# A pre-norm decoder layer on one core: second batch projected early, a written-out tail, and the value bias moved behind Wo

**Profile.** One profiled execution on the slowest core, in us unless ns is written; L12 is line 12 of the kernel. 1 busy time (PEld: TensorE's weight loads), 2 busy tenths in 40 slices (PEclk: granted clock), 3 DMA queues, 4 the chain that ended last, 5 costly groups with the idle time before them and its releaser, 6 DMA issues.

```text
span 295.1 us, 5409 instructions
## 1 busy us (share of the span) xinstructions
PE 253.1 (86%) x2088; PEld 178.9 (61%) x2088; DVE 197.4 (67%) x442; ACT 157.4 (53%) x263; POOL 85.1 (29%) x96
## 2 busy tenths in 40 slices
PE   0777787899899999999999999875989688979894
PEld 0665656666677878868768777643756445534442
DVE  3425648678887997988987987897399342426312
ACT  2331243566657567567557566654664751665360
POOL 7982555604024073023120020022137040004000
PEclk9998796899999999999999999999799997999999
DMA  6890269321130220320230230000000000022004
GB/s 186 178 306 16 107 198 251 110 110 49 66 111 10 107 111 8 109 109 9 109 111 7 109 111 4 0 4 2 0 2 1 2 0 1 0 73 71 0 0 142
DMA packets 17036, 21.41 MB, mean 73 GB/s; under 512 B 3427, under 2 KB 10659, under 8 KB 17011
## 3 DMA queue, kind: packets, MB, share of 16 engines
q1 hardware_dynamic: 16147, 20.15, 21.2%
q10 hardware_dynamic: 864, 0.92, 1.0%
HBM read 5.96 MB, written 2.10 MB: 27 GB/s over the span
## 4 chain that ended last, share of the span: by engine, by line
PE 65%; DVE 18%; ACT 8%; issue 5%; DMA 2%; ACTq 1%; SPq 0%; POOL 0%; DVEq 0%
PE bank L752 21%; PE bank L816 7%; PE mx L789 7%; DVE smax L382 5%; PE bank L930 5%; PE sc L803 4%; PE bank L847 2%; PE bank L758 2%; PE mx L919 2%; PE sc L840 2%; PE bank L876 2%; PE sc L919 2%; DVE stats L344 2%; DMA probs<-in_wv 2%; PE bank L940 2%
## 5 line engine op out<-in xcount | busy, mean ns | idle before, releaser
L382 DVE TENSOR_REDUCE smax<-mx 128x4 f32<-128x1024 f32 x64 | 77.9, 1216 | 14.7 <-PE mx L789 14.2
L602 ACT ACTIVATE probs<-sc 128x1024 f32<-128x1024 f32 x64 | 65.5, 1023 | 41.6 <-PE sc L803 40.8
L262 POOL TENSOR_TENSOR var_eps<-mv,eps 128x2 f32<-128x2 f32 (+1 forms) x20 | 4.0, 201 | 175.8 <-DVE mv L349 175.5
L789 PE MATMUL mx<-ks,qs 64*128 64x256 f32 x256 | 33.3, 339 | 11.5 <-DVE smax L382 11.2
L789 PEld LDWEIGHTS mx<-ks,qs 64*128 64x128 f32 x256 | 19.9, 192 | 25.7 <-DVE smax L382 14.4
L816 PE MATMUL bank<-probs,v 128*32 128x256 f32 x512 | 35.0, 392 | 0.0
L803 PE MATMUL sc<-qs,ks 64*128 64x256 f32 x256 | 27.3, 291 | 0.6 <-ACT probs L602 0.6
L803 PEld LDWEIGHTS sc<-qs,ks 64*128 64x128 f32 x256 | 20.4, 192 | 3.0 <-issue 1.4
L816 PEld LDWEIGHTS bank<-probs,v 128*32 128x32 f32 x512 | 13.6, 111 | 10.9 <-issue 2.7
L930 PE MATMUL bank<-probs,u_sb 128*64 128x512 f32 x64 | 17.6, 641 | 0.7 <-ACT probs L653 0.7
L271 POOL TENSOR_SCALAR xn<-xres,mv,rstd 128x256 f32<-128x256 f32 x14 | 17.1, 1226 | 0.7
(11 more groups left out here) (157 smaller groups left out, 618.5 us busy)
## 6 DMA issues: line engine op xcount, KB each, us to landing
qs<-q_h SPq DMA_DIRECT2D x16, 256.0 KB
ks<-k_h SPq DMA_DIRECT2D x14, 256.0 KB, 2.5
qs<-q_l SPq DMA_DIRECT2D x8, 256.0 KB
out_y<-xres SPq DMA_DIRECT2D x8, 256.0 KB, 2.2
ks<-k_l SPq DMA_DIRECT2D x7, 256.0 KB, 2.4
xres<-in_x SPq DMA_DIRECT2D x1, 1280.0 KB, 6.8
cbuf<-in_ctx SPq DMA_DIRECT2D x1, 960.0 KB, 11.5
xres<-in_x SPq DMA_DIRECT2D x3, 256.0 KB, 3.1
```

The lines of the kernel that those rows point to most:

```text
L382: dve.tensor_reduce(smax[:, c, :, :, i].rearrange("p t j -> p j t"), mx[:, :].rearrange("p (j t n) -> p j t n", j=2, t=NT), AX.X, ALU.max) ...
L602: act.activation(probs[g % 2][:, p % 2 * 2:p % 2 * 2 + 2], sc[:, :].rearrange("p (j t n) -> p j t n", j=2, t=NT), ACT.Exp, scale=SCALE).th ...
L789: last = pe.matmul(chunks(j)[:, t], qs[b % 3][rows, i, c, t * P:(t + 1) * P], ks[b % 3][rows, i, c], start=True, stop=True, tile_position= ...
```

**Old kernel.**

| | before |
|---|---|
| median of 3 runs | 297.19 us (295.71 to 301.74) |
| the profiled execution, its own time | 296.87 us |
| its span | 295.1 us |
| PE busy | 253.1 us (86%) |
| DVE busy | 197.4 us (67%) |
| ACT busy | 157.4 us (53%) |
| POOL busy | 85.1 us (29%) |
| chain that ended last | PE 65%, DVE 18%, ACT 8%, issue 5%, DMA 2% |

**Task.**

```python
def attn(x):                      # x: (8, 256, 256), 16 heads of 16
    q, k, v = (heads(x @ W.T + b) for W, b in ((Wq, bq), (Wk, bk), (Wv, bv)))
    return unheads(softmax(q @ k.T / 4) @ v) @ Wo.T + bo

def xattn(x, ctx, mask):          # ctx: (8, 120, 256)
    Up, Uq = relu(x @ U_w.T), D_param * relu(ctx @ U_w.T)
    return softmax(where(mask, -inf, Up @ Uq.T)) @ ctx

def ffn(x):                       # 256 -> 64 -> 1024 -> 64 -> 256
    return (gelu(x @ U1 @ V1 + b1) @ U2) @ V2 + b2

x = x + attn(layernorm(x))
x = x + xattn(layernorm(x), ctx, mask)
x = x + ffn(layernorm(x))
```

**Change tried.**

- Batches 0 and 1: step one becomes a prologue. Batch 0 is projected and stacked; then batch 1 is normalised, transposed and has its queries and values projected, and half of the context is transposed, before the first maxima. Batch 1's key projection and the context keys follow in slots of step two. TensorE begins with 20 and later 8 transposes of the identity whose results nobody reads.
- Batch 0's maxima alternate between `mx` and `sc`.
- Values: ScalarE copies them out of PSUM (it was VectorE, with an add of `bv`). As the weights of a softmax sum to one, `bv` goes through Wo once and is added to `bo`, in step three, by two matmuls.
- From step ten on each engine's order is written out; the second rank buffer, the banks of the hidden tiles (`HIDDEN`) and of the rank sums (`RANKS`) and the halves of the FFN's output are set one by one.
- `wo`, `uw` are split one step later, and the key stack of batch 0 is issued by SyncE in place of ScalarE.

The diff, cut to its core, in the order VectorE, ScalarE, TensorE, with the begin and the end of the order from step ten on:

```diff
-        rank2 = probs[1][:, 0].rearrange("p t s -> p (t s)")
+        rank2 = [probs[1][:, i].rearrange("p t s -> p (t s)") for i in range(2)]
+        RANKS = (4, 4, 4, 6)
+        HIDDEN = (1, 0, 1, 0, 0, 1, 0, 1, 0, 0, 1, 0, 1, 0, 1, 0)
...
             def maximum(b, p):
                 dve.wait_ge(max_ps, HP * b + p + 1)
                 c, i = divmod(p, PC)
-                dve.tensor_reduce(smax[...], mx[...], AX.X, ALU.max).then_inc(max_out, 1)
+                scored = sc if b == 0 and p % 2 else mx
+                dve.tensor_reduce(smax[...], scored[...], AX.X, ALU.max).then_inc(max_out, 1)
-                dve.tensor_tensor(vsb[b % 3][:, :, :, 0:DH], bank[t].rearrange(...), bv[...], ALU.add).then_inc(v_ok, 1)
+                    if s == 2 and p == 4:
+                        dve.wait_ge(bias_ps, 1)
+                        dve.wait_ge(w_in["attention"], 16 * LOADS["attention"])
+                        dve.tensor_tensor(bo[:], bo[:], bank[7][:, 0:D], ALU.add).then_inc(bias_ok, 1)
...
+            def values(b, t):
+                if b < 3:
+                    act.wait_ge(v_init, b + 1)
+                act.wait_ge(ps["v"], b + 1)
+                act.activation(vsb[b % 3][:, :, :, 0:DH], bank[t].rearrange(...), ACT.Copy).then_inc(v_ok, 1)
...
         def max_scores(b, p):
...
-                wait(pe, max_out, HP * b + p)
+                wait(pe, max_out, HP * b + p if b > 0 else p - 1)
-                        last = pe.matmul(chunks(j)[:, t], ...)
+                        last = pe.matmul(chunks(j if b > 0 or p % 2 == 0 else 2 + j)[:, t], ...)
...
+            def warm(n):
+                for _ in range(n):
+                    pe.transpose(bank[4][:, 0:P], ident[:], ident[:])
+
+            warm(20)
             x_turned(0)
-            for s in range(STEPS):
+            warm(8)
+            pe.wait_ge(xT_l, 1)
+            pe.wait_ge(w_low["wq"], 1)
+            project_rows(5, "wq", xT).then_inc(ps["q"], 1)
+            pe.wait_ge(w_low["wk"], 1)
+            project_rows(7, "wk", xT).then_inc(ps["k"], 1)
+            pe.wait_ge(w_low["wv"], 1)
+            project_tokens(6, "wv", xT).then_inc(ps["v"], 1)
+            x_turned(1)
+            pe.wait_ge(low_ok["k"], NC)
+            context_turned(0, (4, 7))
+            pe.wait_ge(xT_l, 2)
+            project_rows(5, "wq", xT).then_inc(ps["q"], 1)
+            pe.wait_ge(v_ok, 1)
+            project_tokens(6, "wv", xT).then_inc(ps["v"], 1)
+            for s in range(1, STEPS - 1):
                 project, mid, late, post, prev = batches(s)
+                if s == 1:
+                    project = None
...
+                    if s == 1:
+                        if p == 0:
+                            pe.wait_ge(low_ok["q"], 2 * NC)
+                            project_rows(5, "wk", xT).then_inc(ps["k"], 1)
+                        if p in (1, 2):
+                            context_keys(0, p - 1, (4, 7))
+                        if p == 3:
+                            pe.wait_ge(uq_relu, NC)
+                            context_turned(1, (4, 7))
+                        if p in (5, 6):
+                            context_keys(1, p - 5, (4, 7))
...
+                    if s == 2 and p == 3:
+                        pe.wait_ge(bv_ok, 1)
+                        pe.wait_ge(w_in["wo"], 16)
+                        pe.wait_ge(mT_ok[1], 1)
+                        for c in range(NC):
+                            last = pe.matmul(bank[7][:, 0:D], bv_wide[:, c], weights["wo"][0][:, c], start=c == 0, stop=c == NC - 1)
+                        last.then_inc(bias_ps, 1)
...
+            scores(LAST, 0)
+            max_turned(LAST, 1, 0)
+            attend(LAST - 1, NG - 1)
+            post_xs(LAST - 2, 5)
+            scores(LAST, 1)
+            pe.wait_ge(mT_ok[1], B)
+            attention_turned(LAST - 1, (6, 7))
+            scores(LAST, 2)
+            attend(LAST, 0)
+            pe.wait_ge(att_ok, NT * LAST - 1)
+            post_attT(LAST - 1, 6)
+            pe.wait_ge(xs_max, LAST - 1)
+            post_xpT(LAST - 2, 5)
+            scores(LAST, 3)
+            post_proj(LAST - 1, 6)
+            scores(LAST, 4)
+            attend(LAST, 1)
+            post_pv(LAST - 2, 5)
+            scores(LAST, 5)
+            ffn_turned(0, (0, 1))
+            scores(LAST, 6)
+            attend(LAST, 2)
+            scores(LAST, 7)
+            pe.wait_ge(att_ok, NT * LAST)
+            low_rank(0, 7)
+            attend(LAST, 3)
+            post_x1T(LAST - 1, 6)
...
+            hidden(15)
+            rank(14)
+            pe.wait_ge(y_ok, 3)
+            ffn_out(2, 0, 7)
             rank(15)
-            ffn_out(3)
+            ffn_out(2, 1, 5)
+            ffn_out(3, 0, 4)
+            ffn_out(3, 1, 2)
```

More of the change, by code:

```diff
@@ L79, in decoder_layer @@
         minus_half, eps_sb = sb("minus_half", [P, FT]), sb("eps", [P, FT])
+        var_eps = [sb(f"var_eps{i}", [P, FT]) for i in range(3)]
         xres = sb("xres", [P, B, NT, D])
@@ L204, in _ @@
             sp.dma_start(cbuf[:], io["ctx"].rearrange("b s d -> s b d")).then_inc(w_in["ctx"], 16)
+            sp.wait_ge(rows_ok, 2)
+            for n in "qk":
+                for level in range(2):
+                    stack(0, n, level)
+            sp.wait_ge(rows_ok, 3)
+            for level in range(2):
+                stack(1, "q", level)
             for s in range(STEPS):
@@ L208, in _ @@
                     place_max(late, 1)
-                if project is not None:
+                if s == 1:
+                    sp.wait_ge(rows_ok, 4)
+                    for level in range(2):
+                        stack(1, "k", level)
+                    place_max(0, 0)
+                elif project is not None and s > 1:
                     if project < 3:
-                        sp.wait_ge(rows_ok, 2 * project + 3)
+                        sp.wait_ge(rows_ok, 7)
                     else:
@@ L462, in ffn_rank, with ffn_out @@
                 dve.wait_ge(gel_used, NFP * (i + 1))
-                wait(dve, out_ps, 2 * i)
-                dve.tensor_copy(rank2, bank[4]).then_inc(r2_ok, 1)
-            def ffn_out(i):
+                wait(dve, out_ps, 2 * (i - 1))
+                dve.tensor_copy(rank2[i % 2], bank[RANKS[i]]).then_inc(r2_ok, 1)
+            def ffn_out(i, half, t):
                 dve.wait_ge(b2_added, i + 1)
[L468 to L471, removed]
+                dve.wait_ge(out_ps, 2 * i + half + 1)
+                y = xres[:, 2 * i + half]
+                dve.tensor_tensor(y, y, chunks(t), ALU.add).then_inc(y_ok, 1)
             project_stats(0)
+            norm_apply(0, 1, xres[:, 0], xn, NT)
             weight_low("wq")
-            norm_apply(0, 0, xres[:, 0], xn, NT)
+            low_part(5, xT, xT_h, xT_l, 0)
             weight_low("wk")
-            for s in range(STEPS):
+            weight_low("wv")
+            project_stats(1)
+            dve.wait_ge(xT_ps, 1)
+            norm_apply(0, 2, xres[:, 1], xn, NT)
+            for b in range(2):
+                for c in range(NC):
+                    biased_low(b, "q", c, 5, qp, bq)
+                if b == 0:
+                    for c in range(NC):
+                        biased_low(0, "k", c, 7, kp, bk)
+                if b == 0:
+                    low_part(5, xT, xT_h, xT_l, 1)
+            for s in range(1, STEPS - 1):
                 project, mid, late, post, prev = batches(s)
+                if s == 1:
+                    project = None
                 for p in range(HP):
[L480 to L483, removed]
                     if p == 1 and prev is not None:
@@ L487, in _ @@
                         maximum(mid, p)
-                    if p == 0 and s + 1 < B:
+                    if p == 0 and project is not None:
+                        low_part(5, xT, xT_h, xT_l, project)
+                    if s == 1 and p == 1:
+                        for c in range(NC):
+                            biased_low(1, "k", c, 5, kp, bk)
+                    if p == (4 if s == 1 else 0) and s + 1 < B:
                         project_stats(s + 1)
@@ new lines, in _ @@
+            attention_normed(LAST - 1, (6, 7))
+            ffn_stats(0)
+            low_part(6, attT, attT_h, attT_l, LAST - 1)
+            post_sum(LAST - 2)
+            ffn_norm(0)
+            ffn_stats(1)
+            post_add(LAST - 2, 5)
+            first_sum(LAST - 1, 6)
+            ffn_turned(0, (0, 1))
+            norm_apply(1, B - 1, x1[(LAST - 1) % 2], x1n, NT)
+            ffn_low(0, 7)
+            ffn_norm(1)
+            low_part(6, x1T, x1T_h, x1T_l, LAST - 1)
+            attention_normed(LAST, (5, 7))
@@ L560, in _ @@
             ffn_norm(3)
-            ffn_turned(3, (6, 7))
+            ffn_out(0, 0, 7)
+            ffn_out(0, 1, 6)
+            ffn_rank(1)
+            ffn_turned(3, (2, 3))
+            ffn_low(3, 5)
+            ffn_out(1, 0, 7)
+            ffn_out(1, 1, 6)
             ffn_rank(2)
-            ffn_low(3, 5)
```

(153 more changed lines are left out.)

276 lines of the change are left out of this document (117 added, 159 removed).

**Estimate beforehand.** The prediction took TensorE to bound the middle and expected the gain at the two ends: 297.2 - 6 (start) - 3 (tail) - 1 (value copy) + 1 (bias matmuls) = 288.2 us; it predicted 288 us, between 281 and 295.

**Outcome.** The kernel now needs 8.4% less time.

| | before | after |
|---|---|---|
| median | 297.24 us (295.71 to 301.74, 4 runs) | 270.95 us (270.77 to 271.83, 4 runs) |
| ratio, with its 95% interval | 1 | 0.9156 (0.9099 to 0.9214) |
| the profiled execution, its own time | 296.87 us | 271.83 us |
| its span | 295.1 us | 270.0 us |
| PE busy | 253.1 us (86%) | 251.8 us (93%) |

The account below looks back on a forecast made before the run.

Parts of the forecast that it names:

- Where the bound lies: Middle of the kernel, 80 to 105 us: TensorE busy 24.21 of 25 us, so the change can give little there.
- the value copy taken from VectorE: Middle, six full steps: frees one 680 ns VectorE operation per batch, off the path; 1 us gain allowed.
- the bias products: Step three: two wide bias matmuls added on TensorE, taking back the 1 us allowed for the value copy.
- The tail: End of the kernel: named TensorE waits of 8.6 us in all, new waits replacing some; 3 us gain counted.
- the three largest waits of TensorE: Tail: waits on masked maxima 3.4 us, split attention output 2.7 us, normalised rows 2.5 us; 8.6 us in all.
- The second rank buffer: Tail: with freed banks it loosens the FFN; no size of its own within the 3 us counted.
- The start: 20 to 55 us: 12.4 us idle or lost to the lower clock, half counted as gain, 6 us.
- the warm-up transposes: Start: they run while weights load; no gain of their own was counted.
- Filling the wait for the stacked rows: Start: batch 1's projections fill the wait for batch 0's stacked rows; part of the 6 us, no separate size.
- The 6.1 us of waiting for VectorE's reductions: Start: single-buffered maxima wait 6.1 us of the 12.4 us; batch 0's maxima alternate between two score buffers, one idle then.
- The strongest way to the other side: Second batch's projections hold back first maxima by later savings, tail only swaps waits: 296 us; within 2% had 0.25.

**Why the prediction was wrong in size.**

**What the gain was.** The kernel went from 297.24 to 270.95 us, ratio 0.9156 (0.9099 to 0.9214). The main cause is that TensorE, which bounds the kernel, no longer stands idle at the two ends, for it is as busy as before (253.1 us before, 251.8 after): the tail, in which the FFN is woven into the last batches, shrank by 14.3 us (95.4 to 81.1 us behind the last maxima; other executions of the untouched new tail took 81.3 to 83.6 us), the start by 10.7 us (some 1.5 us of them a lower clock in the profiled execution of before), the middle by nothing. With the new tail put alone into the kernel before it took 284.1 us, with the new start alone 285.2 us, where the kernel before took 295.1 us in the runs beside them. The prediction was 288 us, between 281 and 295; the direction was right, and the time fell 10 us below the range.

**Where the bound lies: right.** The prediction held TensorE to be full in the middle and gave nothing to it in sum, 1 us for the value copy taken from VectorE less 1 us for the bias products. From batch 0's last maxima to batch 7's the kernel took 153.2 us before and 153.1 after. That is shown for the two together, not for each, and only within the spread: the same stretch took 151.1 to 153.8 us in the other runs, so a gain of 1 us would not show.

**The tail: the step that failed.** The prediction took the three largest waits of TensorE there, 8.6 us, and counted 3 us, since "new waits will replace some". The tail gave 14.3 us: the sum was too small, and far too much of it was written off.

TensorE stood idle 17.3 us behind the last maxima, and its products ran below full clock part of the time (granted 0.96 on the mean); the idle time fell by 10.9 us and the products' time by 3.4 us. A list of the longest waits is not the idle time: the length of the stretch less the busy time is.

And the waits hardly came back elsewhere. Two of the three were of one kind: an engine that works in program order had been given an operation of the FFN, which nobody needed yet, ahead of the next link of the attention's chain. VectorE normalised and took statistics for the FFN while TensorE waited 3.4 us for the masked maxima; ScalarE loaded the GELU's table and ran two GELUs while TensorE waited 2.7 us for the split attention output. With only these two turned round in the kernel before, four small moves, the stretch fell from 95.4 to 89.6 us, by 5.8 us where the two waits showed 6.1 (4.7 us of it idle time, as another wait grew by 1.4 us), and the kernel took 288.74 us where the runs of before beside it took 296.5 (ratio 0.9757, 0.9659 to 0.9854). The Trainium skill, "TensorE: Matmul & The Clock Gate", section "Architectural detail: the array is 16× 32×32, not 1× 128×128", calls the queues of ScalarE and VectorE strict first in, first out; the traces agree, as the masking ran only when the statistics ahead of it were done, at 205.85 us, and at 200.29 us, right behind its scores, once it stood first.

The second rank buffer, which the prediction named beside the order, is the smaller part: with it taken back the kernel took 273.13 us, not clear of the changed kernel's 270.95, and one new wait of 0.9 us came up in the tail. The other 8 us or so of the tail were not undone one by one; that they are the same kind of wait is argued from the traces (waits of 1.7, 1.6, 1.4 and 0.8 us of before are gone), and is not shown by a run.

**The start: right mechanism, a size too small.** The prediction counted half of 12.4 us of idle and slow time between 20 and 55 us, 6 us. It was 10.7 us in the profiled executions, some 9 us without the lower clock of that one of before. The stretch was cut too late. Ahead of 20 us the kernel before ran batch 0's projections at one product every 0.21 us, about half of the speed that the same products reach at 16.43 us, while the column of the granted clock reads 1.00 there; the prediction corrected by that column and so left this out. It called the warm-up transposes something that runs "while weights load" and gave them nothing; without them the kernel took 274.82 us, 3.9 us more, and batch 0's maxima ended 2.2 us later, which is the part that is shown to be theirs.

Filling the wait for the stacked rows with batch 1's projection was named, and it is the largest part found: with that projection back in step two the kernel took 275.58 us, 4.6 us more, as TensorE then waits 3.0 us for the stacked keys and runs at half speed behind it; batch 0's maxima ended 3.7 us later, about 3.1 us of it by this edit. The 6.1 us of waiting for VectorE's reductions, which the second score buffer was to hide, were hidden mostly by other products: with one buffer the maxima ended 1.8 us later, 1.1 us of it by a stack of keys that landed late in that execution, and the time, 273.4 us (270.37 to 273.86), is not clear of the changed kernel's. Nor was that buffer idle before, as the prediction had it: the context's products stood in it, and the change moved them to other banks. The three together make about 2.2 + 3.1 + 0.7 = 6 us of the 9.5 us by which the change ends batch 0's maxima earlier. What holds the other 3.5 us stays open: the first projection starts 1.2 us earlier, and half of the context keys, which ran from 19.82 to 23.28 us right ahead of the first maxima, now run between the pairs of heads; no run took back either.

**The strongest way to the other side** was that the second batch's projections hold back the first maxima. They do so hardly at all: the first maxima start at 19.00 us with them and at 19.26 us with the projections put back, where they wait for stacked keys that were issued 0.6 us later. By these rows the projections hold them back by some 0.3 us, an estimate; in another execution with the early projections TensorE was done with them 1.1 us before the keys were there.

**What to carry to other kernels.**

Where one engine is full in the middle of a kernel, take the two ends apart: length less busy time of each is the most that closing waits can give (products at the lower clock come on top), and it can be far more than the few longest waits. On engines that work in program order, put the next link of the chain that TensorE waits for ahead of work that only has to be done some time; here four moved calls made the tail 5.8 us shorter. Judge TensorE's clock by the pitch of equal products, above all at the start, and give it something to do while the first loads run: here that brought the first products to full speed in all but one of the profiled executions that had it, and in that one three products later.

**What the runs showed of the hardware that was not expected.**

The granted clock of a stretch can read full while products run at half speed. The kernel before, PE at 10 us; the windows of the trace give 1.00 from 9 to 19 us:

```profile
10.52 0.41 PE L752 MATMUL bank<-xT_l,wq_h 128*128 128x256 f32 x1
10.73 0.41 PE L752 MATMUL bank<-xT_h,wq_l 128*128 128x256 f32 x1
```

256 columns in 0.21 us are 1.2 GHz, the lower of the clock's two levels. TensorE had run only four transposes before that. The Trainium skill, "TensorE: Matmul & The Clock Gate", section "What's actually happening", says that the halved clock is the default and that activity lifts it; the traces agree, with 0.21 us a product behind an idle TensorE and 0.12 us behind the 28 transposes. The Trainium skill, the same page, section "Seeing it yourself", warns that the clock's records have been found unreliable; this case agrees.

VectorE's normalisation can take three and a half times as long beside GpSimd. This is read from the trace and not tested by a run: in the changed kernel two of its instructions took 2.63 us at 182.37 us, while GpSimd added the bias from 182.31 to 184.85 us, and 0.73 us at 221.03 us, when GpSimd was done with its own. The Trainium skill, "SBUF — State Buffer", section "Who interferes with whom", says that tensor_scalar can need the port pair that VectorE shares with GpSimd, and that the later of the two then waits; the trace agrees in that the pair ended 0.15 us after GpSimd's addition.
